# Third layer of a feature-interaction kernel: two tiles of samples per weight block, 256 columns per product

## The chip, the cores and the metric

The kernel runs on one core of a Trainium2 chip. The metric is the device time of one execution in microseconds (us). Engines are named as in the profile: PE is TensorE's matmul stream, PEld its weight loads, DVE is VectorE, ACT is ScalarE, POOL is GpSimd, and SP issues DMAs.

## What is computed

1024 samples each look up 40 table rows of 16 numbers, `e[b, m, d]`. Three layers combine the running state with `e`, and the sum over `d` of each layer's output goes into a small dense network:

```
x = e                                                  # [b, 40, 16]
for k in (k0, k1, k2):                                 # [128, h, 40], h = 40, 128, 128
    x = einsum('bhd,bmd,ohm->bod', x, e, k)            # [b, 128, 16]
    outputs.append(sum(x, axis=-1))                    # [b, 128]
z = concatenate(outputs, axis=1)                       # [b, 384]
h = relu(concatenate([z, dense], 1) @ W_top1 + b_top1) # 512 wide
h = relu(h @ W_top2 + b_top2)                          # 256 wide
y = h @ W_top3                                         # [b, 1]
```

Of the third layer only the sum over `d` is wanted. It is therefore computed as `z3[o, b] = sum over m, h of k2[o, h, m] * G[h, m, b]`, where `G[h, m, b] = sum over d of x2[b, h, d] * e[b, m, d]`. `G` has a 41st field, the plain sum over `d`, which is the second layer's output.

## The kernel before

The samples are cut into 128 blocks of 8. A block has 8 x 16 = 128 rows (sample and `d`). Four blocks make a quad of 32 samples, whose table rows are gathered and loaded together. 16 blocks make a tile of 128 samples (`TB` = 16, `TILES` = 8).

Every engine runs the same hand-written order: for each block `b`, slots `u` = 0 to 9 (`SLOTS`). A slot holds one chunk of layer 2, that is 4 of the 40 fields of one block: three products of 512 columns (lines 487 to 489) into a PSUM bank. Five chunks of a block are "A" chunks: ACT scales the bank's four parts (line 596) into a ring of 8 buffers and POOL adds them up (line 431). The other five are "V" chunks: DVE scales and adds at once (line 711). A and V chunks alternate, three banks are for A and two for V. DVE then merges a block's sums (line 723) into `x2`.

Between the slots lie steps of other layers, at places that tables of numbers give:

- layer 1 of a later quad: 7 products of 512 columns in plain fp32 (line 466, function `layer1`), of 256 columns for the two halves of the first quad;
- `gram(b - 2)` in slot 2 (line 498): one fp32 product of 328 columns that gives `G` of a block, in the bank `g_ps`. ACT copies it into the tile's buffer `G` in slot 4 (`take_gram`, line 605);
- `layer3` (line 508): 40 fp32 products of 128 columns that add up in the same bank `g_ps`, one for each field, with `k2` of the field as weights and `G[:, m, :]` streaming. `L3_AT` cuts them in five parts of 8, in slots 6 to 9 of the second block of the next tile and slot 0 of the third. The last tile's 40 products follow each other at the end;
- `take_z` in slot 1 of that third block: ACT copies the field 40 of `G` (line 611) and the bank `g_ps` (line 613) into `z`. The next `gram`, in slot 2, overwrites `g_ps`, so it waits for `z_out` (`wait_g_ps`); every later one finds the count reached.

The first part of `layer3` waits for `g_out`, the copy of the tile's last `gram`, which ACT does in slot 4 of the same block.

After the last block comes the dense network. Its weights are loaded into a buffer of layer 1 that is free by then (`rotated0`). Its other operands, split into two parts each, lie in a list `free` of 512-column pieces: the buffers `split_late`, `x1h`, `x1l`, the ring `scaled`, and `k2`.

`wait_ge(s, n)` waits until a semaphore has reached `n`; `then_inc` raises it when an instruction is done. In program order, an fp32 product is one row and in the trace it is two matmul records and two weight loads.

Of the kernel before, what the change touches and what calls it, by code (L numbers as in the profile page):

```python
# [6 lines left out]
F32R = mybir.dt.float32r  # L7
# [5 lines left out]
P = 128  # L13
M, D = 40, 16
BATCH = 1024
QC = 512
QB = QC // D
QUADS = BATCH // QB
BB = P // D
JB = QC // P  # L20
BLOCKS = QUADS * JB
TB = P // BB
TILES = BLOCKS // TB
MC = QC // P
CHUNKS = M // MC
M1 = M + 1
# [14 lines left out]
GROUPS = (M // 2 + 1) // TURNS  # L41
# [66 lines left out]
              "ec": ((2, 1),), "x1_high": ((2, 10),), "x1_low": ((3, 0),), "z1": ((3, 2),)}  # L108
FRONTS = {2: FRONT_OF_2, 3: FRONT_OF_3, 4: FRONT_OF_4, 5: FRONT_OF_5}
GRAM_LAG, GRAM_AT, G_AT, MERGE_AT, MERGE_LATE_AT = 2, 2, 4, 1, 4  # L110
L3_AT = {(1, 6): 0, (1, 7): 1, (1, 8): 2, (1, 9): 3, (2, 0): 4}
Z_AT = (2, 1)


def place(name, i, v):
# [18 lines left out]
def cin_tower(nc, e_rows, e_half, dense_t, ids, base, table, w1, b1, w2, b2, w3, k0_first, k0_second, k1_t, k2_t, out):  # L134
# [5 lines left out]
    with ExitStack() as ctx:  # L140
        def sb(name, shape, dt=F32):
            return ctx.enter_context(nc.sbuf_tensor(name, shape, dt))

        def shared(name, shape):
            with nc.sbuf_tensor(name, shape, F32) as tensor:
                pass
            return tensor, sb(name + "_late", shape, F32R)

        def sem(name):
# [2 lines left out]
        ids_all = sb("ids_all", [P, QUADS, EACH], I32)  # L152
        base_sb = sb("base_sb", [P, 2, EACH], I32)
        e = [sb(f"e{i}", [P, EACH * D]) for i in range(3)]
        rotated = [sb(f"rotated{i}", [P, GROUPS + 1, QC]) for i in range(2)]
        split_late = [sb(f"split_late{i}", [P, 5 * QC], F32R) for i in range(2)]
        k0s = sb("k0s", [GP, GROUPS, P])
        x1h = [sb(f"x1h{i}", [P, QC], F32R) for i in range(2)]
        x1l = [sb(f"x1l{i}", [P, QC], F32R) for i in range(2)]
# [3 lines left out]
        k2, k2_late = shared("k2", [P, M * P])  # L163
        scaled, scaled_late = shared("scaled", [P, RING, QC])
        k0b = scaled[0:GP, 0:2, :].rearrange("p a b -> p (a b)")[:, 0:GROUPS * P]\
            .rearrange("p (g o) -> p g o", g=GROUPS)
        partial = sb("partial", [P, 2, 2 * MC, P])
        acc = partial[:, :, 0:MC, :]
        sums = partial[:, :, MC:2 * MC, :].rearrange("p a k o -> p a (k o)")
        x2 = [sb(f"x2{i}", [P, P]) for i in range(2)]  # L170
        mask = sb("mask", [P, BB])
        ebd = [sb(f"ebd{i}", [P, JB, BB, M1]) for i in range(2)]
        G = sb("G", [P, M1, P])
        k1_raw = G[:, 0:M, :].rearrange("p m o -> p (m o)")
        ident = sb("ident", [P, P])
        z = [sb(f"z{i}", [P, B]) for i in range(3)]

# [20 lines left out]
        def pieces(buffer):  # L198
            return [buffer[:, first:first + QC] for first in range(0, buffer.shape[1], QC)]

        free = [*pieces(split_late[0][:]), *pieces(split_late[1][:]),
                x1h[0][:], x1h[1][:], x1l[0][:], x1l[1][:],
                *pieces(scaled_late[:].rearrange("p r c -> p (r c)")), *pieces(k2_late[:])]
        z_hi, z_lo = ([free[6 * half + 3 * part:6 * half + 3 * part + 3] for half in range(2)] for part in range(2))
        h_hi, h_lo = ([free[12 + 6 * part:12 + 6 * part + F1], free[12 + 6 * part + F1:12 + 6 * part + F1 + F2]]
# [9 lines left out]
        def bank(name):  # L215
# [4 lines left out]
        x1_ps, g_ps, f_ps = bank("x1_ps"), bank("g_ps"), bank("f_ps")  # L220
# [18 lines left out]
        g_done, z3_done, mlp_done = sem("g_done"), sem("z3_done"), sem("mlp_done")  # L239
# [3 lines left out]
        scaled_ready, g_out, z_out, mlp_out, split_high = (  # L243
            sem("scaled_ready"), sem("g_out"), sem("z_out"), sem("mlp_out"), sem("split_high"))
# [35 lines left out]
        def seeded_count(b):  # L280
            return MC * (V_AT[b, 0] + 1)

# [155 lines left out]

        @block.tensor
        def _(pe):  # L440
            def wait_g_ps(scalars_before, grams_before, tiles_before):

                pe.wait_ge(ec_ready, scalars_before)
                if grams_before:
                    pe.wait_ge(g_out, grams_before)
                if tiles_before:
                    pe.wait_ge(z_out, tiles_before)

            def scalars(v):
                n, at, cols = UNITS[v]  # L450
                pe.wait_ge(first_in[lane(v, 2)], loaded_count(v))
                if v:
                    b, u = place("scalars", 0, v)
                    grams = max(b + (u >= GRAM_AT) - GRAM_LAG, 0)
                    wait_g_ps(v, grams, max(grams - 1, 0) // TB)
                for j in range(at // P, (at + cols) // P):
                    ins = nc.tensor.transpose(g_ps[:, j * M:(j + 1) * M], rotated[n % 2][0:M, FIRST, j * P:(j + 1) * P],  # L457
                                              ident[0:M, 0:M])
                ins.then_inc(scalars_turned, 1)
# [31 lines left out]
            def gram(b):  # L491
                n = b // JB
                pe.wait_ge(x2_ready, b + 1)
                if b % JB == 0:
                    pe.wait_ge(placed[n % 2], placed_count(n))
                units = 1 + sum((b + GRAM_LAG, GRAM_AT) > place("scalars", 0, v) for v in range(1, len(UNITS)))
                wait_g_ps(units, b, b // TB)
                nc.tensor.matmul(g_ps[:, 0:BB * M1], x2[b % 2][:], ebd[n % 2][:, b % JB, :, :].rearrange("p b m -> p (b m)"),  # L498
                                 start=True, stop=True).then_inc(g_done, 1)

            def layer3(t, part):
                if part == 0:
                    pe.wait_ge(g_out, (t + 1) * TB)
                    if t == 0:
                        pe.wait_ge(k2_in, 16)
                size = M // len(L3_AT)
                for m in range(part * size, (part + 1) * size):
                    ins = nc.tensor.matmul(g_ps[:, 0:P], k2[:, m * P:(m + 1) * P], G[:, m, :],  # L508
                                           start=(m == 0), stop=(m == M - 1))
                if part == len(L3_AT) - 1:  # L510
                    ins.then_inc(z3_done, 1)

            pe.wait_ge(pool_const, 5)
# [5 lines left out]
            for b in range(BLOCKS):  # L519
                for u, chunk in enumerate(SLOTS[b]):  # L520
                    if chunk is not None:
                        layer2(*chunk)
                    if u == GRAM_AT and b >= GRAM_LAG:
                        gram(b - GRAM_LAG)
                    if b >= TB and (b % TB, u) in L3_AT:
                        layer3(b // TB - 1, L3_AT[b % TB, u])
                    for name, i, v in front_steps(b, u):
                        if name == "scalars":
                            scalars(v)
                        elif name == "layer1":  # L530
                            layer1(v, i)
            for b in range(BLOCKS - GRAM_LAG, BLOCKS):
                gram(b)
            for part in range(len(L3_AT)):
                layer3(TILES - 1, part)

            (w1h, w2h, w3h, w1dh, dense_h), (w1l, w2l, w3l, w1dl, dense_l) = operands_hi, operands_lo
            for done, (half, layer, f) in enumerate(JOBS):
# [10 lines left out]
                else:  # L549
                    wh, wl, size = (w2h, w2l, H2) if layer == 1 else (w3h, w3l, 1)  # L550
# [4 lines left out]
                for i, (wh_i, wl_i, in_hi, in_lo) in enumerate(factors):  # L555
# [4 lines left out]
                    ins = nc.tensor.matmul(ps, wh_i, in_lo, start=False, stop=(i == len(factors) - 1))  # L560
# [3 lines left out]
        def _(act):  # L564
# [34 lines left out]

            def take_gram(b):  # L600
                act.wait_ge(g_done, b + 1)
                k = b % TB
                if k == 0 and b:
                    act.wait_ge(z3_done, b // TB)
                nc.scalar.copy(G[:, :, k * BB:(k + 1) * BB],
                               g_ps[:, 0:BB * M1].rearrange("p (b m) -> p m b", m=M1)).then_inc(g_out, 1)

            def take_z(t):
                samples = slice(t * P, (t + 1) * P)
                act.wait_ge(g_out, (t + 1) * TB)  # L610
                nc.scalar.copy(z[1][:, samples], G[:, M, :])
                act.wait_ge(z3_done, t + 1)
                nc.scalar.copy(z[2][:, samples], g_ps[:, 0:P]).then_inc(z_out, 1)  # L613


            for part in range(CHUNKS):
# [12 lines left out]
            for b in range(BLOCKS):  # L629
                for u, chunk in enumerate(SLOTS[b]):  # L630
                    if chunk is not None and chunk[0] == "A":
                        scale_chunk(*chunk[1:])
                    if u == G_AT and b >= GRAM_LAG:
                        take_gram(b - GRAM_LAG)
                    if b >= TB and (b % TB, u) == Z_AT:
                        take_z(b // TB - 1)
                    for name, i, v in front_steps(b, u):
                        if name == "first":
                            copy_first(v)
                        elif name == "ec":  # L640
                            take_scalars(v)
                        elif name == "x1_high":
                            take_x1(v)
# [6 lines left out]
            act.wait_ge(z1_out, len(UNITS))  # L650
            for half in range(2):
                if half == 1:
                    take_z(TILES - 1)
                    act.wait_ge(z_out, TILES)
                for i in range(3):
                    nc.scalar.copy(z_hi[half][i], z[i][:, half * QC:(half + 1) * QC]).then_inc(split_high, 1)
            for done, (half, layer, f) in enumerate(JOBS):
# [5 lines left out]
                part = PARTS.index((half, layer, f))  # L663
# [163 lines left out]
```

## Time and profile before

| | us |
|---|---|
| median of 3 runs | 1332.97 (1332.70 to 1337.54) |
| profiled execution | 1336.19 |
| its span, from the first to the last instruction | 1334.4 |
| PE busy | 1286.0 (96%) |
| PEld busy | 966.8 |
| DVE busy | 1019.3 |
| POOL busy | 972.7 |
| ACT busy | 833.1 |
| layer 3 (L508), busy, 640 records | 79.5 |

The table gives times of one profiled execution, apart from its first row. Busy time of PE counts the union of the matmuls' durations. A matmul's duration runs over its neighbours, since matmuls are pipelined; how fast they follow each other is read from their starts.

### The profile page before, as it was taken

Reading aid. Unit: us, or ns where it says so; the run is one execution under the profiler, and the core shown is the slowest. Engines: PE = TensorE matmul, PEld = TensorE weight load, DVE = VectorE, ACT = ScalarE, POOL = GpSimd, SP = SyncE. Lnnn points to the kernel's source line nnn. Section 1 sums busy time; section 2 is a strip of 40 time slices with the busy share of each in tenths; the row PEclk is TensorE's granted clock in tenths of the full one; section 3 lists DMA queues with packets and bytes.
Section 4 is the critical chain, followed back from the end, with each engine's and each line's share of the span. In section 5 each row is a group of like instructions: output and inputs, shape, how many; then the busy total and the mean of one; then the engine's idle time right before and its main releaser. Section 6 shows DMA issues by size and latency. Waiting matters only on the chain.

```text
span 1334.4 us, 20762 instructions
## 1 busy us (share of the span) xinstructions
PE 1286.0 (96%) x5482; PEld 966.8 (72%) x5482; DVE 1019.3 (76%) x2924; ACT 833.1 (62%) x2861; POOL 972.7 (73%) x846
## 2 busy tenths in 40 slices
PE   2999999999999999999999999999999999999988
PEld 1676777777777777777777777777777777777866
DVE  4777885888868886788858888688867888588853
ACT  3566664666656665666646666566756667466832
POOL 7778985888868886688858888688866888555710
PEclk9899999999999999999999999999999999999989
DMA  6623331333312223232213333122222322120000
GB/s 178 152 67 74 89 69 39 68 69 67 67 25 53 66 66 69 65 68 55 51 36 68 69 67 67 31 53 60 66 68 66 68 60 48 34 66 21 26 0 1
DMA packets 130114, 81.17 MB, mean 61 GB/s; under 512 B 91131, under 2 KB 98811, under 8 KB 129868
## 3 DMA queue, kind: packets, MB, share of 16 engines
q1 hardware_dynamic: 119606, 77.08, 23.7%
q0 software_dynamic: 10240, 2.64, 3.1%
q8 instruction: 44, 0.72, 0.2%
q14 instruction: 74, 0.61, 0.2%
q10 hardware_dynamic: 150, 0.12, 0.0%
HBM read 73.23 MB, written 3.94 MB: 58 GB/s over the span
## 4 chain that ended last, share of the span: by engine, by line
PE 92%; DMA 2%; POOL 2%; ACT 1%; DVE 1%; issue 1%; SPq 0%; POOLq 0%; DVEq 0%
PE x_ps L466 14%; PE y_act L487 11%; PE y_act L488 11%; PE y_act L489 11%; PE y_dve L487 10%; PE y_dve L488 10%; PE y_dve L489 10%; PE g_ps L508 6%; PE g_ps L498 5%; POOL partial L431 1%; DMA ebd<-ec 1%; ACT scaled L596 1%; PE g_ps L457 1%; POOL e L391 1%; DMA rotated<-e_half 1%
## 5 line engine op out<-in xcount | busy, mean ns | idle before, releaser
L596 ACT ACTIVATE scaled<-y_act,ec 128x128 f32<-128x128 f32 x2572 | 734.9, 372 | 401.3 <-PE y_act L489 395.1
L711 DVE SCALAR_TENSOR_TENSOR partial<-y_dve,ec,partial 128x128 f32<-128x128 f32 x2528 | 701.7, 342 | 253.4 <-PE y_dve L489 231.2
L431 POOL TENSOR_TENSOR partial<-partial,scaled 128x512 f32<-128x512 f32 x387 | 499.7, 1291 | 102.4 <-ACT scaled L596 78.1
L391 POOL DMA_INDIRECT e<-in_table,ids_all x320 | 306.2, 957 | 56.4 <-issue 23.3
L487 PE MATMUL y_act<-k1h,x1h 128*128 128x512 f32 x643 | 336.4, 523 | 1.8 <-issue 1.7
L487 PE MATMUL y_dve<-k1h,x1h 128*128 128x512 f32 x637 | 279.0, 438 | 2.2 <-DVE partial L711 1.2
L431 POOL TENSOR_TENSOR partial<-scaled 128x512 f32<-128x512 f32 x128 | 164.8, 1287 | 139.6 <-ACT scaled L596 132.0
L488 PE MATMUL y_act<-k1l,x1h 128*128 128x512 f32 x643 | 253.1, 394 | 0.0
L489 PE MATMUL y_act<-k1h,x1l 128*128 128x512 f32 x643 | 252.0, 392 | 0.0
L488 PE MATMUL y_dve<-k1l,x1h 128*128 128x512 f32 x637 | 249.4, 392 | 0.0
L489 PE MATMUL y_dve<-k1h,x1l 128*128 128x512 f32 x637 | 249.0, 391 | 0.0
L466 PE MATMUL x_ps<-rotated,k0s 120*128 120x512 f32 (+1 forms) x462 | 232.0, 587 | 0.9 <-DVE rotated L679 0.9
L487 PEld LDWEIGHTS y_act<-k1h,x1h 128*128 128x128 f32 x643 | 121.0, 188 | 60.5 <-issue 31.8
L488 PEld LDWEIGHTS y_act<-k1l,x1h 128*128 128x128 f32 x643 | 121.5, 189 | 54.2 <-issue 29.1
L487 PEld LDWEIGHTS y_dve<-k1h,x1h 128*128 128x128 f32 x637 | 119.9, 188 | 43.9 <-DVE partial L711 16.4
L488 PEld LDWEIGHTS y_dve<-k1l,x1h 128*128 128x128 f32 x637 | 119.8, 188 | 40.0 <-issue 16.9
L679 DVE TENSOR_TENSOR rotated<-f_ps,rotated 120x1024 f32<-120x1024 f32 (+2 forms) x132 | 138.2, 1050 | 5.4 <-DMA rotated<-e_rows 2.8
L723 DVE TENSOR_REDUCE x<-partial 128x128 f32<-128x512 f32 (+1 forms) x128 | 140.8, 1100 | 0.0
L489 PEld LDWEIGHTS y_act<-k1h,x1l 128*128 128x128 f32 x643 | 120.8, 188 | 26.9
L489 PEld LDWEIGHTS y_dve<-k1h,x1l 128*128 128x128 f32 x637 | 119.7, 188 | 25.6
L498 PE MATMUL g_ps<-ebd,x 128*128 128x328 f32 x256 | 94.0, 449 | 14.9 <-ACT z L613 6.9
L466 PEld LDWEIGHTS x_ps<-rotated,k0s 120*128 120x128 f32 x462 | 88.1, 193 | 19.8 <-issue 1.9
(123 smaller groups left out, 548.3 us busy)
## 6 DMA issues: line engine op xcount, KB each, us to landing
rotated<-e_rows SPq DMA_DIRECT2D x93, 560.0 KB
rotated<-e_rows SPq DMA_DIRECT2D x93, 80.0 KB
e<-in_table,ids_all POOLq DMA_INDIRECT x320, 2.9
ebd<-ec SPq DMA_DIRECT2D x256, 10.0 KB
G<-in_k_t SPq DMA_DIRECT2D x5, 512.0 KB, 8.4
k<-in_k_t SPq DMA_DIRECT2D x1, 2560.0 KB, 17.5
e_rows<-e SPq DMA_DIRECT2D x31, 80.0 KB, 2.4
rotated<-e_half SPq DMA_DIRECT2D x6, 280.0 KB
```

The costliest lines, as they stand in the source:

```text
L391: pool.indirect_dma_start(e[n % 3][:, g * D:(g + 1) * D], None, table, bass.IndirectOffsetOnAxis(ap=ids_all[:, n, g:g + 1], axis=0))\
L431: nc.gpsimd.tensor_tensor(into, first, scaled[:, i % RING, :], ALU.add).then_inc(sum_step, 1)
L466: nc.tensor.matmul(x1_ps[:, at:at + cols], k0s[:, g, :], rotated[n % 2][0:GP, g, at:at + cols], start=(g == 0), stop=(g == GROUPS - 1)).th ...
L487: nc.tensor.matmul(dst[:], hi, k1h[:, cols], start=True, stop=False)
L488: nc.tensor.matmul(dst[:], hi, k1l[:, cols], start=False, stop=False)
L489: nc.tensor.matmul(dst[:], lo, k1h[:, cols], start=False, stop=True).then_inc(ready, 1)
L498: nc.tensor.matmul(g_ps[:, 0:BB * M1], x2[b % 2][:], ebd[n % 2][:, b % JB, :, :].rearrange("p b m -> p (b m)"), start=True, stop=True).the ...
L508: ins = nc.tensor.matmul(g_ps[:, 0:P], k2[:, m * P:(m + 1) * P], G[:, m, :], start=(m == 0), stop=(m == M - 1))
L596: ins = nc.scalar.activation(scaled[:, i % RING, k * P:(k + 1) * P], y_act[i % YA][:, k * P:(k + 1) * P], ACT.Copy, scale=ec[n % 4][:, j, ...
L679: nc.vector.tensor_tensor(rows, own, rows, ALU.mult).then_inc(pair_ready, 1)
L711: nc.vector.scalar_tensor_tensor(out=into, in0=y_dve[i % YD][:, k * P:(k + 1) * P], scalar=ec[n % 4][:, j, m:m + 1], in1=into if c else su ...
L723: nc.vector.tensor_reduce(x2[b % 2][:], terms.rearrange("p k o -> p o k"), AX.X, ALU.add)\
```

## The change

Tiles are grouped into parties: `PARTIES` holds (first block, number of blocks). Three parties have 32 blocks (two tiles, 256 samples), and the last two tiles are parties of 16 blocks. `G` grows to `[128, 41, 256]`, and a product of layer 3 streams 256 columns for the first three parties and 128 for the last two. The 40 products of a party are cut in six parts of 6, 7, 7, 7, 7 and 6, in slots 5 to 9 of the second block after the party's end and slot 0 of the third. `take_z` stands where it stood, and copies 256 columns. To make room, `split_late` is dropped: the dense network's late operands go into the 8 pieces of `rotated1`, the other buffer of layer 1.

```diff
+PARTIES = [*((first, 2 * TB) for first in range(0, BLOCKS - 2 * TB, 2 * TB)),
+           (BLOCKS - 2 * TB, TB), (BLOCKS - TB, TB)]
+ENDS = [first + size for first, size in PARTIES]
+PARTY = max(size for first, size in PARTIES)
+PARTY_OF_BLOCK = [i for i, (first, size) in enumerate(PARTIES) for k in range(size)]
...
-L3_AT = {(1, 6): 0, (1, 7): 1, (1, 8): 2, (1, 9): 3, (2, 0): 4}
-Z_AT = (2, 1)
+L3_AT = {(2, 5): (0, 6), (2, 6): (6, 13), (2, 7): (13, 20), (2, 8): (20, 27), (2, 9): (27, 34), (3, 0): (34, 40)}
+Z_AT = (3, 1)
+
+def party_due(b, u, at):
+    for i, end in enumerate(ENDS[:-1]):
+        if (b - end + 1, u) in at:
+            return i
...
-        rotated = [sb(f"rotated{i}", [P, GROUPS + 1, QC]) for i in range(2)]
-        split_late = [sb(f"split_late{i}", [P, 5 * QC], F32R) for i in range(2)]
+        rotated_even = sb("rotated0", [P, GROUPS + 1, QC])
+        rotated_odd, rotated_late = shared("rotated1", [P, GROUPS + 1, QC])
+        rotated = [rotated_even, rotated_odd]
...
-        G = sb("G", [P, M1, P])
-        k1_raw = G[:, 0:M, :].rearrange("p m o -> p (m o)")
+        G = sb("G", [P, M1, PARTY * BB])
+        k1_raw = G[:].rearrange("p m b -> p (m b)")[:, 0:M * P]
...
-        free = [*pieces(split_late[0][:]), *pieces(split_late[1][:]),
-                x1h[0][:], x1h[1][:], x1l[0][:], x1l[1][:],
+        free = [*pieces(rotated_late[:].rearrange("p g c -> p (g c)")), x1h[0][:], x1h[1][:], x1l[0][:], x1l[1][:],
...
-                wait_g_ps(units, b, b // TB)
+                wait_g_ps(units, b, PARTY_OF_BLOCK[b])
...
-            def layer3(t, part):
-                if part == 0:
-                    pe.wait_ge(g_out, (t + 1) * TB)
-                    if t == 0:
+            def layer3(i, first_field, end_field):
+                samples = PARTIES[i][1] * BB
+                if first_field == 0:
+                    pe.wait_ge(g_out, ENDS[i])
+                    if i == 0:
                         pe.wait_ge(k2_in, 16)
-                size = M // len(L3_AT)
-                for m in range(part * size, (part + 1) * size):
-                    ins = nc.tensor.matmul(g_ps[:, 0:P], k2[:, m * P:(m + 1) * P], G[:, m, :],
+                for m in range(first_field, end_field):
+                    ins = nc.tensor.matmul(g_ps[:, 0:samples], k2[:, m * P:(m + 1) * P], G[:, m, 0:samples],
                                            start=(m == 0), stop=(m == M - 1))
...
-            def take_z(t):
-                samples = slice(t * P, (t + 1) * P)
-                act.wait_ge(g_out, (t + 1) * TB)
-                nc.scalar.copy(z[1][:, samples], G[:, M, :])
-                act.wait_ge(z3_done, t + 1)
-                nc.scalar.copy(z[2][:, samples], g_ps[:, 0:P]).then_inc(z_out, 1)
+            def take_z(i):
+                first, size = PARTIES[i]
+                samples = slice(first * BB, (first + size) * BB)
+                act.wait_ge(g_out, ENDS[i])
+                nc.scalar.copy(z[1][:, samples], G[:, M, 0:size * BB])
+                act.wait_ge(z3_done, i + 1)
+                nc.scalar.copy(z[2][:, samples], g_ps[:, 0:size * BB]).then_inc(z_out, 1)
```

On PE, before, from the third chunk after the last `gram` of a tile (block 17, slot 5) to the second part of layer 3 (L508; `x8` counts products, L466 is layer 1):

```order
L487 MATMUL y_act<-k1h,x1h 128x512
L488 MATMUL y_act<-k1l,x1h 128x512
L489 MATMUL y_act<-k1h,x1l 128x512
L487 MATMUL y_dve<-k1h,x1h 128x512
L488 MATMUL y_dve<-k1l,x1h 128x512
L489 MATMUL y_dve<-k1h,x1l 128x512
L508 MATMUL g_ps<-G,k 128x128 x8
L466 MATMUL x_ps<-rotated,k0s 128x512
L487 MATMUL y_act<-k1h,x1h 128x512
L488 MATMUL y_act<-k1l,x1h 128x512
L489 MATMUL y_act<-k1h,x1l 128x512
L508 MATMUL g_ps<-G,k 128x128 x8
```

The same stretch after the change, from slot 5 of block 33; the lines are 14 higher (layer 3 is L522, layer 1 L480):

```order
L501 MATMUL y_act<-k1h,x1h 128x512
L502 MATMUL y_act<-k1l,x1h 128x512
L503 MATMUL y_act<-k1h,x1l 128x512
L522 MATMUL g_ps<-G,k 128x256 x6
L501 MATMUL y_dve<-k1h,x1h 128x512
L502 MATMUL y_dve<-k1l,x1h 128x512
L503 MATMUL y_dve<-k1h,x1l 128x512
L522 MATMUL g_ps<-G,k 128x256 x7
L480 MATMUL x_ps<-rotated,k0s 128x512
L501 MATMUL y_act<-k1h,x1h 128x512
L502 MATMUL y_act<-k1l,x1h 128x512
L503 MATMUL y_act<-k1h,x1l 128x512
```

The first part of layer 3 now comes ahead of the V chunk of slot 6, so three chunks and not four lie between it and the last `gram`.

On ACT, before, from the copy of that last `gram` (L605) over the cast of layer 1's output (L585) to the two copies of `take_z`:

```order
L605 COPY G<-g_ps 128x41x8
L596 ACTIVATE scaled<-y_act,ec 128x128 x12
L585 CAST x1h<-x_ps 128x512
L596 ACTIVATE scaled<-y_act,ec 128x128 x4
L611 COPY z<-G 128x128
L613 COPY z<-g_ps 128x128
```

and after:

```order
L620 COPY G<-g_ps 128x41x8
L610 ACTIVATE scaled<-y_act,ec 128x128 x12
L599 CAST x1h<-x_ps 128x512
L610 ACTIVATE scaled<-y_act,ec 128x128 x4
L627 COPY z<-G 128x256
L629 COPY z<-g_ps 128x256
```

The order is the same, and the copies of `take_z` are twice as wide.

## Rows read from the trace of the kernel before

**Rows 1.** The page: busy us of each engine, share, instructions; slices with PE's clock.

```profile
PE 1286.0 (96%) x5482; PEld 966.8 (72%) x5482; DVE 1019.3 (76%) x2924; ACT 833.1 (62%) x2861; POOL 972.7 (73%) x846
...
PE   2999999999999999999999999999999999999988
...
PEclk9899999999999999999999999999999999999989
```

**Rows 2.** The page: the chain that ended last, by engine.

```profile
PE 92%; DMA 2%; POOL 2%; ACT 1%; DVE 1%; issue 1%; SPq 0%; POOLq 0%; DVEq 0%
```

**Rows 3.** Who PE waited for: us in total, times, longest us.

```profile
PE g_ps L498 <- ACT z L613: 6.9, 7, 1.0
...
PE y_act L487 <- issue: 1.7, 1, 1.7
...
PE y_dve L487 <- DVE partial L711: 1.2, 1, 1.2
```

**Rows 4.** PE's timeline, 210 to 235 us: start, duration, line, product, count.

```profile
211.87 0.39 PE L487 MATMUL y_dve<-k1h,x1h 128*128 128x512 f32 x1
...
214.33 1.02 PE L466 MATMUL x_ps<-rotated,k0s 120*128 120x512 f32 x2
214.79 0.80 PE L487 MATMUL y_act<-k1h,x1h 128*128 128x512 f32 x1
215.44 0.39 PE L488 MATMUL y_act<-k1l,x1h 128*128 128x512 f32 x1
...
218.38 1.95 PE L508 MATMUL g_ps<-G,k 128*128 128x128 f32 x16
220.08 0.47 PE L487 MATMUL y_act<-k1h,x1h 128*128 128x512 f32 x1
220.40 0.39 PE L488 MATMUL y_act<-k1l,x1h 128*128 128x512 f32 x1
220.63 0.40 PE L489 MATMUL y_act<-k1h,x1l 128*128 128x512 f32 x1
...
227.14 0.39 PE L489 MATMUL y_dve<-k1h,x1l 128*128 128x512 f32 x1
228.52 0.79 PE L498 MATMUL g_ps<-ebd,x 128*128 128x328 f32 x2 [0.98 <-ACT z L613]
```

**Rows 5.** PE's timeline, 40 to 57 us: products of 256 columns in fp32 (L466).

```profile
40.29 1.03 PE L466 MATMUL x_ps<-rotated,k0s 120*128 120x256 f32 x4
40.97 0.59 PE L487 MATMUL y_act<-k1h,x1h 128*128 128x512 f32 x1
41.39 0.40 PE L488 MATMUL y_act<-k1l,x1h 128*128 128x512 f32 x1
```

**Rows 6.** ACT's timeline around the last `gram` of a tile and its `take_z`.

```profile
211.72 0.45 ACT L605 COPY G<-g_ps 128x328 f32<-128x328 f32 x1
...
227.89 0.32 ACT L611 COPY z<-G 128x128 f32<-128x128 f32 x1
228.08 0.29 ACT L613 COPY z<-g_ps 128x128 f32<-128x128 f32 x1
```

**Rows 7.** Groups by line: records, busy us, mean ns of one, idle before them.

```profile
L596 ACT ACTIVATE scaled<-y_act,ec 128x128 f32<-128x128 f32 x2572 | 734.9, 372 | 401.3 <-PE y_act L489 395.1 <-issue 2.9
L622 ACT COPY y_dve<-G 128x512 f32<-128x512 f32 x6 | 3.5, 578 | 0.0
L611 ACT COPY z<-G 128x128 f32<-128x128 f32 x8 | 2.5, 312 | 0.0
```

**Rows 8.** Groups by line and shape on PE: records, busy us, mean ns of one.

```profile
L466 PE MATMUL x_ps<-rotated,k0s 120*128 120x512 f32 x434 | 223.4, 596 | 0.0
...
L508 PE MATMUL g_ps<-G,k 128*128 128x128 f32 x640 | 79.5, 280 | 0.5 <-ACT G L605 0.5
```

**Rows 9.** Who POOL waited for, from 173 to 212.5 us, four blocks ahead of layer 3.

```profile
POOL partial L431 <- ACT scaled L596: 3.7, 4, 2.3
```

**Rows 10.** The same from 328.5 to 368 us, ahead of the second tile's layer 3.

```profile
POOL partial L431 <- ACT scaled L596: 4.1, 6, 2.2
```

More of the change, by code:

```diff
@@ L440, in _, with wait_g_ps @@
         def _(pe):
-            def wait_g_ps(scalars_before, grams_before, tiles_before):
+            def wait_g_ps(scalars_before, grams_before, parties_before):
                 pe.wait_ge(ec_ready, scalars_before)
@@ L445, in wait_g_ps @@
                     pe.wait_ge(g_out, grams_before)
-                if tiles_before:
-                    pe.wait_ge(z_out, tiles_before)
+                if parties_before:
+                    pe.wait_ge(z_out, parties_before)
             def scalars(v):
@@ L454, in scalars @@
                     grams = max(b + (u >= GRAM_AT) - GRAM_LAG, 0)
-                    wait_g_ps(v, grams, max(grams - 1, 0) // TB)
+                    wait_g_ps(v, grams, sum(end < grams for end in ENDS))
                 for j in range(at // P, (at + cols) // P):
@@ L496, in gram @@
                 units = 1 + sum((b + GRAM_LAG, GRAM_AT) > place("scalars", 0, v) for v in range(1, len(UNITS)))
-                wait_g_ps(units, b, b // TB)
+                wait_g_ps(units, b, PARTY_OF_BLOCK[b])
                 nc.tensor.matmul(g_ps[:, 0:BB * M1], x2[b % 2][:], ebd[n % 2][:, b % JB, :, :].rearrange("p b m -> p (b m)"),
                                  start=True, stop=True).then_inc(g_done, 1)
-            def layer3(t, part):
-                if part == 0:
-                    pe.wait_ge(g_out, (t + 1) * TB)
-                    if t == 0:
+            def layer3(i, first_field, end_field):
[3 more added lines that the diff above has]
+                    if i == 0:
                         pe.wait_ge(k2_in, 16)
-                size = M // len(L3_AT)
-                for m in range(part * size, (part + 1) * size):
-                    ins = nc.tensor.matmul(g_ps[:, 0:P], k2[:, m * P:(m + 1) * P], G[:, m, :],
+                for m in range(first_field, end_field):
+                    ins = nc.tensor.matmul(g_ps[:, 0:samples], k2[:, m * P:(m + 1) * P], G[:, m, 0:samples],
                                            start=(m == 0), stop=(m == M - 1))
-                if part == len(L3_AT) - 1:
+                if end_field == M:
                     ins.then_inc(z3_done, 1)
@@ L524, in _ @@
                         gram(b - GRAM_LAG)
-                    if b >= TB and (b % TB, u) in L3_AT:
-                        layer3(b // TB - 1, L3_AT[b % TB, u])
+                    due = party_due(b, u, L3_AT)
+                    if due is not None:
+                        layer3(due, *L3_AT[b - ENDS[due] + 1, u])
                     for name, i, v in front_steps(b, u):
@@ L533, in _ @@
                 gram(b)
-            for part in range(len(L3_AT)):
-                layer3(TILES - 1, part)
+            layer3(len(PARTIES) - 1, 0, M)
             (w1h, w2h, w3h, w1dh, dense_h), (w1l, w2l, w3l, w1dl, dense_l) = operands_hi, operands_lo
@@ L601, in take_gram @@
                 act.wait_ge(g_done, b + 1)
-                k = b % TB
-                if k == 0 and b:
-                    act.wait_ge(z3_done, b // TB)
+                i = PARTY_OF_BLOCK[b]
+                k = b - PARTIES[i][0]
+                if k == 0 and i:
+                    act.wait_ge(z3_done, i)
                 nc.scalar.copy(G[:, :, k * BB:(k + 1) * BB],
                                g_ps[:, 0:BB * M1].rearrange("p (b m) -> p m b", m=M1)).then_inc(g_out, 1)
-            def take_z(t):
-                samples = slice(t * P, (t + 1) * P)
-                act.wait_ge(g_out, (t + 1) * TB)
-                nc.scalar.copy(z[1][:, samples], G[:, M, :])
-                act.wait_ge(z3_done, t + 1)
-                nc.scalar.copy(z[2][:, samples], g_ps[:, 0:P]).then_inc(z_out, 1)
+            def take_z(i):
[5 more added lines that the diff above has]
+                nc.scalar.copy(z[2][:, samples], g_ps[:, 0:size * BB]).then_inc(z_out, 1)
             for part in range(CHUNKS):
@@ L634, in _ @@
                         take_gram(b - GRAM_LAG)
-                    if b >= TB and (b % TB, u) == Z_AT:
-                        take_z(b // TB - 1)
+                    due = party_due(b, u, [Z_AT])
+                    if due is not None:
+                        take_z(due)
                     for name, i, v in front_steps(b, u):
@@ L652, in _ @@
                 if half == 1:
-                    take_z(TILES - 1)
-                    act.wait_ge(z_out, TILES)
+                    take_z(len(PARTIES) - 1)
+                    act.wait_ge(z_out, len(PARTIES))
                 for i in range(3):
```

## The prediction

> **What bounds the kernel now.** I read the page first: PE is busy for 96% of the span, in every slice but the first and the last few, and its clock is granted in full in nearly all of them [rows 1]. The chain that ended last lies on PE for 92% [rows 2]. So the time is the sum of what PE streams, and an edit is worth what it takes out of PE's stream or out of PE's waits. PE's waits come next: in the steady part there is one kind, the `gram` that waits for `take_z`, 7 times and 6.9 us in all [rows 3]. ACT, on the other hand, has 401 us of idle time ahead of its scaling, nearly all of it waiting for PE [rows 7], so work on ACT costs time only where PE waits for that very instruction. Last I read PE's timeline over one run of layer 3, for the pace of its products. There a matmul's duration misleads: a product of 512 columns lasts 0.39 us, yet the next starts 0.23 us after it [rows 4]. I use starts throughout.
>
> **The change, part by part.**
>
> *The columns.* One part of layer 3 is 8 products, 16 records of 128 columns. It starts at 218.38; the product behind it has its second record at 220.40, and one record of 512 columns takes 0.23, so the part ends at 220.17 and took 1.79 us, 0.112 us a record [rows 4]. Two tiles cost 10 such parts, 17.9 us. After the change a party costs 80 records of 256 columns. The kernel already has this shape, in layer 1 of the half quads: 4 records start at 40.29, and what follows puts their end at 41.39 - 0.23 = 41.16, so 0.87 us for four, 0.2175 each [rows 5]. 80 of them are 17.4 us. The gain is 0.5 us a party, **1.5 us** for three. Bounds: two records of 512 columns run from 214.33 to 215.44 - 0.23 = 215.21, 0.44 each [rows 4]; the line through 0.112 at 128 and 0.44 at 512 gives 0.221 at 256, 17.7 us a party and a gain of 0.6 in all. From the other side, 256 columns at the two cycles each that 0.44 us for 512 amounts to at 2.4 GHz are 0.213 us, 17.1 a party and a gain of 2.5. I take the row of the shape itself. So twice the columns take almost twice the time.
>
> *The waits for take_z.* A `gram` waits for the two copies after a layer 3, at seven boundaries now and at four after the change. The profile calls one wait 0.98 us, measured from the modelled end of the matmul before. By starts it is 228.52 - (227.14 + 0.23) = 1.15 us [rows 4], so 8.05 us in seven. ACT comes to the copies only at 227.89, after the cast and the scaling of slot 1, and the second copy's end at 228.37 releases PE 0.15 us later [rows 6]. Neither moves; but both copies become 256 columns wide at three boundaries. A copy of 128 columns takes 312 ns and one of 512 takes 578 [rows 7], so 128 more columns cost 89 ns, and two copies 0.18 us: a wait of 1.33. Three of these and one of 1.15 are 5.1 us: a gain of **2.9 us**. Bounds: with only the second copy on the path 1.24 a wait, a gain of 3.2; with both copies doubled (0.6 us more) 1.75 a wait, a gain of 1.65.
>
> *A new wait at the start of layer 3.* The first part moves one slot ahead, in front of the V chunk that now starts at 211.87 [rows 4], but it still needs ACT's copy of the last `gram`, which runs from 211.72 to 212.17 [rows 6]. Before, layer 3 came at 212.55 and found it done. Now PE is there at 211.87 and, with the 0.15 us from an ACT copy's end to PE's start seen above, starts at 212.32. What queues behind is the whole stream of PE. This costs 0.45 us at four boundaries, **-1.8 us**. Bounds: 0.36 with a hand-over of 0.06, and 0.53 if the first weight load, which now waits too and was under the chunk before, shows with some 0.08 us; 1.4 to 2.1 in all. The last tile's layer 3 stands where it stood.
>
> *Edits with no cost of their own.* The copy of a `gram` writes into a wider `G`, the same 328 elements in the same runs of 8; 128 such copies lie in ACT's idle time [rows 7], and only four are waited for. If each took twice as long, that wait would grow by 0.45 us four times, 1.8 us. The seventh tile has six parts for five, with the same 80 records. The dense network's operands change their address, not their number or order, and no wait is added. No DMA and no step of SP or POOL moves. Layer 3 leaves the blocks after tiles 0, 2 and 4, so ACT, DVE and POOL lose the pauses that it gave them there; that cover is a rival below.
>
> **Sum:** 1.5 + 2.9 - 1.8 = 2.6 us, with all bounds at their worst 0.2 and at their best 4.3. The profiled execution took 1336.2 us with a span of 1334.4; it would take 1333.6. It lies 3.2 us above the median, in a part of the spread that the three runs show (4.8 us from lowest to highest) and that I can't take from one trace, so I set the sum against the median: 1332.97 - 2.6 = **1330.4 us**, 0.2% less. About 0.5%, 6.7 us here, is what a measurement of this kernel can tell from no change.
>
> **The rivals.**
>
> *A product costs by the record, not by the column.* Someone who reads durations sees 280 ns for 128 columns and 596 ns for 512 [rows 8]: 105 ns for each 128 more, so 385 for 256 against 560 for two of 128, 31% less. On the six tiles' share of layer 3's busy time, 6/8 of 79.5 us, that is 18.6 us, with the waits' 1.1 us 19.7: **1313 us**. Against it: the starts, which put 256 columns at 0.2175 and 128 at 0.112 [rows 4, 5]. The Trainium skill says the like in "TensorE: Matmul & The Clock Gate", section "Back-to-back issue gap": a sustained stream of weight loads and products runs at about 81 ns a product with 128 columns and 131 ns with 512, so that columns are cheap and small products pay for their weights. By that ratio, some 98 to 81 for 256 to 128, I estimate 21 us for the columns in place of 1.5. This case's trace disagrees: 0.112 us for 128 fp32 columns and 0.44 us for 512 are nearly in proportion [rows 4].
>
> *Slower: the pauses were needed.* POOL starts late, and early in the kernel PE stops once ahead of an A chunk (1.7 us, with no releaser named) and once for DVE ahead of a V chunk (1.2 us) [rows 3], both before 113 us. The first layer 3, at 212 us, gives POOL and DVE five parts of 1.79 us, 9 us, to catch up; it moves 16 blocks back. If they were still behind, those two stops could come back in each of four groups of four blocks, 4 x 2.9 = 11.6 us, less the 2.6: **1342 us**. It decides from the point where POOL no longer gets through with its sums within four blocks. Against it: in the four blocks ahead of that layer 3, POOL waits for ACT four times, 3.7 us, as it does a tile later, 4.1 us [rows 9, 10]. It has caught up by itself, and the rest of the kernel repeats every four blocks.
>
> *The waits eat it all.* If the copies of `take_z` double and ACT's copy of a `gram` into the wider buffer doubles too, the waits are 1.65 less and 3.6 more, and with the columns' 1.5 the sum is -0.45: **1333.4 us**. For it: no row shows copies with this stride. Against it: the runs of 8 elements stay, and wider copies grow by 89 ns for 128 columns [rows 7].
>
> **How the numbers follow.** The forecast has 80%, the waits that eat it 13%, the pauses 4%, the price by the record 3%. The range takes in the sum's bounds, 1328.7 to 1332.8, and the third rival, and some 2 us on each side for the spread of the runs: 1326.5 to 1335.5. It leaves out the first two rivals and about a tenth of the rest. Faster by over 0.5% (below 1326.3) gets 7%: the price by the record, and 4% for the spread. Slower by over 0.5% (above 1339.6) gets 5%: the pauses, and 1% for the spread. Within it, 88%.
>
> **What would show it.** In the new trace, six records of 256 columns should follow each other at 0.215 to 0.22 us; at some 0.14 the first rival holds. PE's waits should have four of a `gram` for `take_z`, 1.0 to 1.2 us as the profile counts them, and four new ones of layer 3 for the copy of a `gram`, some 0.3 us as it counts. PE should have no wait between 113 us and the first layer 3, now near 358 us; any there speaks for the pauses. The prediction is wrong if PE's stream slows outside of layer 3, or if the new wait is well over 0.5 us.

## The result, and the profile after

The changed kernel takes 1331.2 us (median of 17 runs, 1329.2 to 1334.6) where the kernel before took 1334.1 beside it (17 runs, 1332.0 to 1337.9). The ratio is 0.9979, with a 95% interval of 0.9970 to 0.9987: 2.8 us less, a small gain that this many runs can tell from none. The page after, with the lines that answer to [rows 1] and [rows 2]:

```profile
span 1328.7 us, 20257 instructions
...
PE 1282.0 (96%) x5242; PEld 956.9 (72%) x5242; DVE 1018.5 (77%) x2924; ACT 834.7 (63%) x2855; POOL 974.1 (73%) x846
...
PE 93%; POOL 2%; DMA 1%; ACT 1%; DVE 1%; issue 1%; POOLq 0%; SPq 0%; DVEq 0%
```

240 of 5482 matmul records are gone, 4%, and PE is busy for 96% of the span as before: the bound has not moved.

The spans of the two profiled executions differ by 5.8 us, about twice the change. Where that lies is read from a landmark that both have, the `gram` of block 14 (ahead of all layer 3) and that of block 124 (behind all of it but the last tile's). PE's timeline of the kernel before:

```profile
198.67 0.71 PE L498 MATMUL g_ps<-ebd,x 128*128 128x328 f32 x2
...
1263.48 0.71 PE L498 MATMUL g_ps<-ebd,x 128*128 128x328 f32 x2
```

and after:

```profile
196.19 0.71 PE L512 MATMUL g_ps<-ebd,x 128*128 128x328 f32 x2
...
1258.26 0.71 PE L512 MATMUL g_ps<-ebd,x 128*128 128x328 f32 x2
```

Between the landmarks lie 1064.81 us before and 1062.07 after, **2.74 us less**, which is the change. The 2.48 us ahead of them lie before any layer 3, and the 0.56 behind them in the tail. In both places PE's granted clock differs between the two executions; the tail also reads the late operands at their new place, and these two traces don't tell the one from the other. Stretches by engine, of the kernel before (us and, behind the engines, PE's granted clock):

```profile
50.00:70.00 20.00, 17.00 (x53) 10.57 (x52) 13.54 (x33) 8.06 (x29) 12.31 (x12) 0.83 0.67 165
...
1265.00:1300.00 35.00, 29.40 (x146) 22.79 (x144) 19.29 (x42) 15.89 (x39) 6.95 (x6) 0.85 0.00 0
```

and after:

```profile
50.00:70.00 20.00, 19.19 (x73) 12.62 (x72) 16.51 (x39) 11.49 (x42) 16.37 (x15) 1.00 0.68 176
...
1265.00:1300.00 35.00, 28.85 (x146) 22.12 (x146) 17.51 (x33) 12.08 (x22) 2.64 (x3) 0.90 0.00 0
```

In the profiled execution of the kernel before, PE ran part of the stretch from 50 to 70 us at 1.2 GHz, and a longer part of the tail. The granted clock differs from one execution to the next: over the whole span it was 0.993 to 0.997 in the 17 runs of the changed kernel. So the experiments below are read in two ways: by the ratio of the times, and by the stretch between the landmarks, in which the granted clock is 1.00 in all nine traces.

The party's run of layer 3 in PE's timeline (compare [rows 4]):

```profile
354.48 0.39 PE L503 MATMUL y_act<-k1h,x1l 128*128 128x512 f32 x1
355.07 2.86 PE L522 MATMUL g_ps<-G,k 128*128 128x256 f32 x12 [0.20 <-ACT G L620]
357.57 0.58 PE L501 MATMUL y_dve<-k1h,x1h 128*128 128x512 f32 x1
358.00 0.39 PE L502 MATMUL y_dve<-k1l,x1h 128*128 128x512 f32 x1
...
363.03 3.18 PE L522 MATMUL g_ps<-G,k 128*128 128x256 f32 x14
365.87 0.58 PE L501 MATMUL y_dve<-k1h,x1h 128*128 128x512 f32 x1
366.28 0.40 PE L502 MATMUL y_dve<-k1l,x1h 128*128 128x512 f32 x1
...
378.78 0.39 PE L503 MATMUL y_dve<-k1h,x1l 128*128 128x512 f32 x1
380.38 0.79 PE L512 MATMUL g_ps<-ebd,x 128*128 128x328 f32 x2 [1.21 <-ACT z L629]
380.76 0.64 PE L501 MATMUL y_act<-k1h,x1h 128*128 128x512 f32 x1
```

and the copy that its first part waits for, on ACT:

```profile
354.57 0.45 ACT L620 COPY G<-g_ps 128x328 f32<-128x328 f32 x1
```

The part at 363.03 has 14 records and ends at 366.28 - 0.23 = 366.05: 3.02 us, **0.216 us a record**. The first part could have started at 354.48 + 0.23 = 354.71 and started at 355.07, and its 12 records took until 358.00 - 0.23 = 357.77, which is 2.70 us where 12 at that pace take 2.59. The `gram` starts 380.38 - (378.78 + 0.23) = 1.37 us late, and the product behind it starts 0.38 us after it.

PE's waits after (us in total, times, longest), for [rows 3]:

```profile
PE g_ps L512 <- ACT z L629: 4.6, 4, 1.2
PE y_act L501 <- issue: 1.7, 1, 1.7
...
PE g_ps L522 <- ACT G L620: 1.3, 5, 0.5
...
PE y_dve L501 <- DVE partial L728: 1.2, 1, 1.2
```

Four waits for `take_z` in place of seven, and a new one, ACT's copy of the last `gram`, at four boundaries (0.2 us each as counted; the fifth, 0.5, is the last tile's and was there before).

### The profile page after: what moved, and what is told of

It reads as the page before. It is cut to its first block, busy times and chain, and to the rows that moved or that the text cites. A ratio compares the mean times of both kernels' runs of the same rounds, so it can differ in the third digit from the quotient of the medians.

```text
span 1328.7 us, 20257 instructions
## 1 busy us (share of the span) xinstructions
PE 1282.0 (96%) x5242; PEld 956.9 (72%) x5242; DVE 1018.5 (77%) x2924; ACT 834.7 (63%) x2855; POOL 974.1 (73%) x846
## 4 chain that ended last, share of the span: by engine, by line
PE 93%; POOL 2%; DMA 1%; ACT 1%; DVE 1%; issue 1%; POOLq 0%; SPq 0%; DVEq 0%
PE x_ps L480 14%; PE y_act L501 11%; PE y_act L502 11%; PE y_act L503 11%; PE y_dve L501 11%; PE y_dve L502 11%; PE y_dve L503 11%; PE g_ps L522 5%; PE g_ps L512 5%; POOL partial L445 1%; PE g_ps L471 1%; ACT scaled L610 1%; POOL e L405 1%; DMA rotated<-e_half 1%; PE y_dve L572 0%
## 5 line engine op out<-in xcount | busy, mean ns | idle before, releaser
L480 PE MATMUL x_ps<-rotated,k0s 120*128 120x512 f32 (+1 forms) x462 | 231.5, 586 | 1.6 <-DVE rotated L696 1.6
L480 PEld LDWEIGHTS x_ps<-rotated,k0s 120*128 120x128 f32 x462 | 89.1, 193 | 21.4 <-issue 2.2
```

The costliest lines, as they stand in the source:

```text
L480: nc.tensor.matmul(x1_ps[:, at:at + cols], k0s[:, g, :], rotated[n % 2][0:GP, g, at:at + cols], start=(g == 0), stop=(g == GROUPS - 1)).th ...
```

## The experiments

The theory is the prediction's: PE's stream is the time, layer 3 costs by its columns, and what it adds beyond them are two waits at each boundary. Its rivals are a price by the record, pauses that the other engines need, and waits whose cause is something else than ACT's order. The table gives the ratio to the kernel before, as it ran beside each (medians of 1333.4 us for slot6, zswap, early_z and tiles16, and 1335.2 us for early_z_single, halfcols and no_l3), and the stretch from the `gram` of block 14 to that of block 124; the expected values stand beside the runs.

| kernel | median, us | ratio (95%) | stretch, us | against after |
|---|---|---|---|---|
| before | 1334.1 | | 1064.81 | +2.74 |
| after | 1331.2 | 0.9979 (0.9970 to 0.9987) | 1062.07 | |
| slot6 | 1329.0 | 0.9969 (0.9958 to 0.9979) | 1060.04 | -2.03 |
| zswap | 1329.9 | 0.9970 (0.9957 to 0.9982) | 1061.00 | -1.07 |
| early_z | 1324.0 | 0.9930 (0.9911 to 0.9948) | 1054.68 | -7.39 |
| early_z_single | 1325.7 | 0.9937 (0.9919 to 0.9954) | 1056.37 | -5.70 |
| tiles16 | 1336.8 | 1.0027 (1.0015 to 1.0039) | 1068.22 | +6.15 |
| halfcols | 1306.7 | 0.9788 (0.9768 to 0.9808) | 1037.09 | -24.98 |
| no_l3 | 1268.1 | 0.9503 (0.9485 to 0.9521) | 1000.82 | -61.25 |

### The start of layer 3 (slot6)

```diff
-L3_AT = {(2, 5): (0, 6), (2, 6): (6, 13), (2, 7): (13, 20), (2, 8): (20, 27), (2, 9): (27, 34), (3, 0): (34, 40)}
+L3_AT = {(2, 6): (0, 8), (2, 7): (8, 16), (2, 8): (16, 24), (2, 9): (24, 32), (3, 0): (32, 40)}
```

> The changed kernel, but layer 3 starts in slot 6 again, in five parts of 8 products of 256 columns (as many parts as before the change). My theory: the new wait of PE at the start of layer 3 is only the slot, since ACT's copy of the last gram ends 0.36 us after PE comes to it; so the four waits of 0.20 us (as the profile counts them) and the 0.1 us of the exposed first weight load vanish, 4 x 0.47 = 1.9 us less than the changed kernel, a ratio to the kernel before of about 0.9965. Rival: the copy into the wider G is what is late, or parts of 8 products stop ACT and DVE long enough to cost something; then a wait stays at the first part, or PE waits elsewhere, and the time is that of the changed kernel, 0.998.

The stretch is 2.03 us shorter than after. PE's waits have only one for the copy of a `gram` left, the last tile's:

```profile
PE g_ps L512 <- ACT z L629: 4.6, 4, 1.2
...
PE g_ps L522 <- ACT G L620: 0.5, 1, 0.5
```

So the wait was the slot's. One slot later the copy is done, and the wider `G`, which slot6 keeps, does not delay it: the copy takes 450 ns on average after the change (449 before). slot6 also has one part fewer, and what that is worth was not tried by itself. The times alone don't tell slot6, or the next run, zswap, from the changed kernel, since their intervals overlap; the traces do.

### The order of the two copies (zswap)

```diff
-                act.wait_ge(g_out, ENDS[i])
-                nc.scalar.copy(z[1][:, samples], G[:, M, 0:size * BB])
                 act.wait_ge(z3_done, i + 1)
                 nc.scalar.copy(z[2][:, samples], g_ps[:, 0:size * BB]).then_inc(z_out, 1)
+                act.wait_ge(g_out, ENDS[i])
+                nc.scalar.copy(z[1][:, samples], G[:, M, 0:size * BB]).then_inc(z_mid_out, 1)
```

ACT also waits for `z_mid_out` before it overwrites `G` and before it reads `z` at the end.

> The changed kernel, but ACT copies the layer 3 sum from PSUM first and the field of G second, so that the next gram is released by the first of the two copies. My theory: the wait of a gram for take_z (1.21 us as the profile counts it, three times, and 0.99 once) is ACT coming late to two copies, so it shrinks by the start-to-start of the two, 0.28 us three times and 0.19 once: 1.0 us in all, to about 0.93 and 0.80 us. Rival: the wait is set by PSUM or by the hand-over and not by the copies, then it stays at 1.21.

PE's waits, and the wait in the timelines of PE and ACT:

```profile
PE g_ps L513 <- ACT z L629: 3.5, 4, 0.9
```

```profile
378.72 0.39 PE L504 MATMUL y_dve<-k1h,x1l 128*128 128x512 f32 x1
380.02 0.79 PE L513 MATMUL g_ps<-ebd,x 128*128 128x328 f32 x2 [0.91 <-ACT z L629]
```

```profile
379.49 0.39 ACT L629 COPY z<-g_ps 128x256 f32<-128x256 f32 x1
```

1.21 became 0.91, and the stretch is 1.07 us shorter. So the copy that went behind had 0.3 us of the 1.2. By starts 380.02 - (378.72 + 0.23) = 1.07 us are left: 0.54 until ACT comes to its copy at 379.49, 0.39 for that copy, and 0.14 until PE starts. Half of what is left is that ACT comes late.

### No waits at the boundaries (early_z)

```diff
-L3_AT = {(2, 5): (0, 6), (2, 6): (6, 13), (2, 7): (13, 20), (2, 8): (20, 27), (2, 9): (27, 34), (3, 0): (34, 40)}
-Z_AT = (3, 1)
+L3_AT = {(2, 6): (0, 10), (2, 7): (10, 20), (2, 8): (20, 30), (2, 9): (30, 40)}
+Z_AT = (3, 0)
```

> The changed kernel, but layer 3 in four parts of 10 products in slots 6 to 9, and the copies of take_z one slot earlier, ahead of ACT's cast of layer 1. My theory (PE's stream is the time, and these waits are all that layer 3 adds to it): all eight waits at the boundaries vanish, 4 x 0.47 + 3 x 1.37 + 1.15 = 7.1 us less than the changed kernel, about 1324 us, a ratio to the kernel before of about 0.9926. Rival: bursts of 4.3 us leave ACT, DVE or POOL with a backlog that PE then meets, so that part of the gain turns into waits for a bank; then the ratio is 0.995 or more and PE shows waits ahead of lines 501.

The copies can come a slot earlier because the last part of layer 3 does too. 7.39 us less in the stretch where 7.1 were expected. From 113 us to 1250 us, ahead of the tail, PE waits for nothing at all. A part of 20 records and the `gram` behind the party, in PE's timeline:

```profile
355.68 4.48 PE L522 MATMUL g_ps<-G,k 128*128 128x256 f32 x20
359.99 1.02 PE L480 MATMUL x_ps<-rotated,k0s 120*128 120x512 f32 x2
...
378.59 0.39 PE L503 MATMUL y_dve<-k1h,x1l 128*128 128x512 f32 x1
378.82 0.71 PE L512 MATMUL g_ps<-ebd,x 128*128 128x328 f32 x2
379.12 0.65 PE L501 MATMUL y_act<-k1h,x1h 128*128 128x512 f32 x1
```

The `gram` follows its neighbour after 0.23 us, without a wait, and the next product follows the `gram` after 0.30 us. After the change that took 0.38 us (380.38 to 380.76): a `gram` that waited costs 0.08 us more behind its start, too. Four times that is the 0.3 us by which early_z beat its sum. ACT's copy out of PSUM now runs at 376.09, 2.7 us ahead of it:

```profile
376.09 0.37 ACT L629 COPY z<-g_ps 128x256 f32<-128x256 f32 x1 [2.88 <-PE g_ps L522]
```

Bursts of 4.3 us leave no backlog that PE would meet. This is the fastest version: 0.7% under the kernel before.

### The columns alone (tiles16, early_z_single)

tiles16 is the changed kernel with parties of one tile:

```diff
-PARTIES = [*((first, 2 * TB) for first in range(0, BLOCKS - 2 * TB, 2 * TB)),
-           (BLOCKS - 2 * TB, TB), (BLOCKS - TB, TB)]
+PARTIES = [(first, TB) for first in range(0, BLOCKS, TB)]
```

> The changed kernel with all parties of one tile, so every product of layer 3 has 128 columns again, while the six parts from slot 5 on, the wider G and the late operands' place stay. My theory: no gain from columns or from fewer boundaries is left, and the wait at the start of layer 3 comes seven times: 7 x 0.47 = 3.3 us slower than the kernel before, a ratio of 1.0025, and seven gram waits of 0.98 us as before. Rival: the gain came from the buffers' new places or from the six parts; then it is at or under 1.000.

One thing is not as expected there: `G` has the width of the largest party, so with parties of one tile it is back at 128 samples, and tiles16 says nothing of the wider `G`. It is slower than the kernel before, by 0.27% and, in the stretch, by 3.41 us. Neither the late operands' place nor six parts brings anything; the early start, with the sixth part, costs 3.41 / 7 = 0.49 us at each of seven boundaries:

```profile
PE g_ps L511 <- ACT z L628: 6.9, 7, 1.0
...
PE g_ps L521 <- ACT G L619: 1.9, 8, 0.5
```

early_z_single makes the same edit to early_z, so its `G` is narrow too:

> Parties of one tile, 128 columns per product, with layer 3 in four parts of 10 products in slots 6 to 9 and the copies of take_z ahead of ACT's cast: the kernel before without its waits at the boundaries. My theory: 7 x 1.15 = 8.1 us less than the kernel before, a ratio of 0.994, and no wait at any boundary; what the wide products add to that is their columns alone, 3 x 0.64 = 1.9 us, so this kernel stands 1.9 us above early_z (1324.0). Rival: pairs of tiles are worth more than their columns and their waits (fewer switches, fewer pauses), then it stands 4 us or more above early_z.

In the stretch it stands 1056.37 - 1054.68 = 1.69 us above early_z, where 1.9 were expected, and 8.44 us under the kernel before, where 8.1 were. The times agree (1325.7 against 1324.0), though they were taken beside different runs of the kernel before and their intervals overlap. Where no boundary waits, the pairs of tiles are worth their columns and nothing more, and the wider `G` of early_z, which is in this difference, costs no more than the 0.2 us between 1.69 and 1.9. Most of what early_z gains, 8.44 of 10.13 us in the stretch, needs no wide product.

### The price of a column (halfcols)

```diff
-                    ins = nc.tensor.matmul(g_ps[:, 0:samples], k2[:, m * P:(m + 1) * P], G[:, m, 0:samples],
+                    ins = nc.tensor.matmul(g_ps[:, 0:P], k2[:, m * P:(m + 1) * P], G[:, m, 0:P],
```

> The changed kernel, but each product of layer 3 streams 128 columns in the three large parties too: half of the samples' third layer is left out, with as many products, parts and waits. My theory (a product costs by its columns): 240 records fall from 0.216 to 0.112 us, 24.9 us less than the changed kernel, a ratio to the kernel before of about 0.979. Rival (a product costs by the record): by the durations' ratio, 385 to 560, two records of 128 are worth 1.45 of 256; from 0.112 for 128 that is 0.154 for 256, so about 10 us less at most, a ratio of 0.990 or more.

24.98 us less in the stretch against 24.9 expected by the column, and 10 at most by the record; a price by the record is out. In PE's timeline a part of 14 records of 128 columns, and what ends it:

```profile
363.71 1.72 PE L522 MATMUL g_ps<-G,k 128*128 128x128 f32 x14
365.19 0.48 PE L501 MATMUL y_act<-k1h,x1h 128*128 128x512 f32 x1
365.51 0.39 PE L502 MATMUL y_act<-k1l,x1h 128*128 128x512 f32 x1
```

365.51 - 0.23 - 363.71 = 1.57 us, 0.112 a record: half the columns, 0.52 of the time, with the same records, weight loads and waits.

### The pauses (no_l3)

```diff
+                if end_field == M:
+                    pe.wait_ge(g_out, ENDS[i])
...
+                    fields = range(M) if first_field == 0 else range(M - 1, M)
+                    for m in fields:
+                        ins = nc.tensor.matmul(g_ps[:, 0:samples], k2[:, m * P:(m + 1) * P], G[:, m, 0:samples],
+                                               start=(m == fields[0]), stop=(m == M - 1))
```

> The changed kernel, but of the 40 products of layer 3 only the last field's is left in the first four parties, in slot 0 before take_z; the last party is whole. 39/40 of the third layer of 896 samples are left out, and with them the pauses that layer 3 gave ACT, DVE and POOL. My theory (nothing needs those pauses): the time falls by the whole stream, 3 x 78 x 0.216 + 78 x 0.112 = 59.3 us, and by the four waits at layer 3's start, 1.9 us: 61 us less than the changed kernel, a ratio to the kernel before of about 0.952, and between 113 us and the tail PE waits for take_z alone. Rival (the pauses were needed): POOL or DVE falls behind without them, PE waits ahead of A or V chunks in the steady part, and less than 55 us are gained.

61.25 us less in the stretch, 61 expected. PE's waits from 113 to 1190 us, all of them:

```profile
PE g_ps L512 <- ACT z L629: 4.6, 4, 1.2
```

With one product of layer 3 left at a boundary in place of 40, PE waits for no bank of an A or a V chunk. So ACT, DVE and POOL don't need layer 3's pauses to keep up with PE.

## Why the prediction was right, point by point

The forecast was 2.6 us less and 1330.4 us; measured are 2.8 us by the ratio, 2.74 in the trace, and 1331.2 us. The kernel before took 1334.1 in the longer series, not the 1333.0 of its first three runs, so the forecast by the difference is nearer than the one by the time. No change by over 0.5% had 88%, and so it came. Term by term:

- **The columns.** Forecast 0.2175 us a record and 1.5 us in all; measured 0.216, so 80 records take 17.3 us against 17.9, and three parties gain 0.64 each, 1.9 us. The shape of the row was right, its division was not: in the trace, the four records of layer 1 start at 40.29, 40.51, 40.73 and 40.94, 0.216 apart, and the prediction divided the time to an inferred end by four. early_z_single measures the same term as 1.7, with the products that stand around layer 3. So the forecast was 0.2 to 0.4 too low, within its bounds.
- **The waits for take_z.** Forecast 1.33 us a wait with 256 columns, measured 1.37. Three of these and one of 1.15 are 5.3 us against 8.05: a gain of 2.8, forecast 2.9. Left out of the sum were the 0.08 us behind the start of each `gram` that waited, seven before and four after, another 0.2 us of gain. zswap shows that the copies' length counts, and early_z that the whole wait goes when they and the last part of layer 3 move one slot.
- **The new wait.** Forecast 0.45 us at four boundaries. Measured are a start 0.36 us late and 0.11 more in the first part, 0.47 together and 1.9 us in all, forecast 1.8. The split was off: the hand-over from ACT's copy to PE's first record takes 0.05 us here (the copy starts at 354.57 and lasts 0.45), not the 0.15 of the `gram`, but the first part then shows 0.11 us that other parts don't. The forecast's bounds had both, as a hand-over of 0.06 and a first weight load of 0.08. slot6 takes the wait away (2.0 us), tiles16 has it seven times (3.4 us).
- **Edits at no cost.** tiles16 has the late operands' new place and the six parts with none of the gain, and is slower by 3.4 us where the new wait alone makes 3.3. The wider `G` is in the changed kernel and slot6, where the copy of a `gram` takes what it took before, and in the difference of early_z and early_z_single.
- **The sum.** With early_z_single's 1.7 for the columns and the 0.2 us behind the waiting `gram`s, the terms are 1.7 + 3.0 - 1.9 = 2.8 us, against 2.74 in the trace. Each missed by 0.1 to 0.2 us; no large errors cancelled.
- **The rivals.** The price by the record falls with halfcols: 0.216 us for 256 fp32 columns against 0.112 for 128 is 1.9 to 1. The prediction's estimate from the figures of the Trainium skill in "TensorE: Matmul & The Clock Gate", section "Back-to-back issue gap" (81 ns a product with 128 columns, 131 ns with 512), was 1.2 to 1, and this trace disagrees with it. The pauses fall with no_l3, and in the changed kernel's own trace PE has no wait from 113 us up to layer 3's first part. "The waits eat it all" needed slower copies; ACT's copy of a `gram` kept its 450 ns in the wider buffer.

What the forecast of 2.6 us hid is that the change carries a gain of 4.7 us and a loss of 1.9 of its own making, and that 5.6 us of waiting for `take_z` (with the 0.08 us of each) were left in reach: early_z takes back both.

## What to carry to other kernels

Where a product already streams at the rate of its columns, making it wider saves only the small fixed part of each record, here 2 x 0.112 - 0.216 = 0.008 us; read the distance of starts for two widths before counting instructions. On an engine that is the bound, look at what it waits for at the boundaries of a stage: moving two copies of 0.4 us, and the part of layer 3 that they follow, by one slot was worth more than the wider products (1.4 us at a boundary of two tiles against 0.6). And when a step is moved earlier, compare the place with the end of what it reads, in the trace: moving up by one slot of 0.7 us cost two thirds of that. Last, a run that takes one thing back may take back another: in tiles16 the width of `G` went with the parties.

## What the runs showed of the hardware that was not expected

- The first part of layer 3, whose first weight load must wait as well, takes 0.11 us more than its 12 records at pace, and the `gram` that waits 0.08 us; where nothing is waited for (early_z), a part of 20 records takes 359.99 - 355.68 = 4.31 us, 0.2155 a record, and shows nothing of the kind. The weight loads fit that. After the change, the load starts with the product that it is for, at 355.07:

```profile
355.07 0.94 PEld L522 LDWEIGHTS g_ps<-G,k 128*128 128x128 f32 x5 [0.62 <-ACT G L620]
```

and in early_z it starts at 355.45, 0.23 us ahead of the product at 355.68, under the chunk before:

```profile
355.45 1.28 PEld L522 LDWEIGHTS g_ps<-G,k 128*128 128x128 f32 x6
```

No run releases the load and holds back the product alone, so that the exposed load is the cause is argued and not shown.
- The profiled executions differ by 2.5 us before the change can act, with a granted clock of 0.83 in one and 1.00 in the other from 50 to 70 us. In the trace before, PE waits 3.0 us for a transfer, up to the `gram` at 57.07 us, and from there to 62.5 us the granted clock is 0.50; the trace after has no such wait, and its clock is 1.00 in that stretch. For a change of 2.7 us two spans say little; the distance of two landmarks at full clock gave each of the seven experiments within 0.35 us of what was expected.
